# Second cross attention: form of the short tile's scores, place of the softmax sums, and place of one operand split

## The diff under test

- The scores of the short tile of 65 keys were two matmuls with 65 columns of weights for each pair. They become four with 64 columns, the form of the full tiles: two for the first 64 keys, two for the key that is left and 63 columns behind it (the next pair's keys, or zeros), whose results nobody reads.
- The sums ("z") of two pairs of heads followed the broadcast behind their outputs. They are now computed in one run with the outputs of the next two pairs, ahead of the broadcast; only the last ones of a batch stay behind the first broadcast of the next batch. GpSimd's sums have four buffers instead of two.
- The split of the first chunk: the high half's copy on ScalarE moves from ahead of the last pair's exponentials to the end of the batch's list; the low half on VectorE moves behind the first maximum of the next batch ("l").
- The list of the last batch is written anew with these steps. A small tile of maxima (`mx5`) lies elsewhere.

```diff
--- before.py
+++ after.py
@@ -102,7 +102,7 @@
     return jobs
 
 
-def attention(jobs, begins=False, ahead=True, ends=False):
+def attention(jobs, begins=False, ahead=True):
 
     jobs, order, begun = list(jobs), [], 0
 
@@ -141,66 +141,68 @@
     for pr in range(HP):
         outputs = [("o", pr // 2 - 1)] if pr % 2 == 0 and (pr or not begins) else []
         order.append(("s", pr))
-        if ends:
-            order += outputs
         fill(3.2)
         order.append(("m", pr))
-        if outputs and not ends:
+        if pr == 0:
+            order.append(("l", 0))
+        if outputs:
+
+            order += [("z", pr // 2 - 2)] if pr != 2 else []
             order += outputs
         else:
             fill(0.9)
         order.append(("b", pr))
-        order += [("z", g) for _, g in outputs]
+        if pr == 0 and outputs:
+            order.append(("z", -1))
         split()
-        if pr == HP - 1 and ahead:
-            order.append(("g", 0))
         fill(5.5 if outputs else 4.6, ("e", pr))
-    if ends:
-        order += [("o", HP // 2 - 1), ("z", HP // 2 - 1)]
+    if ahead:
+        order.append(("g", 0))
     return order + jobs
 
 
 LATE4 = [("w", t) for t in piece_tiles(KC - 1)]
 EARLY4 = projections()[:-len(LATE4)]
-FIRST4 = [("h", 0), ("q", 0)] + EARLY4[:-2] + [("g", 0)] + EARLY4[-2:]
+FIRST4 = [("h", 0), ("q", 0)] + EARLY4 + [("g", 0)]
 BATCH4 = [attention(LATE4 + EARLY4, begins=b == 0, ahead=b < B - 2) for b in range(B - 1)]
-CONTROL4 = "sohgq-mbpzeRNrEUA0C"
+CONTROL4 = "sohgq-mbpzelRNrEUA0C"
 
 
 
 
 LAST4 = [
     ("0", 0), ("p", (("w", 10), 7)),
-    ("s", 0), ("o", -1), ("w", 10), ("p", (("w", 11), 9)), ("m", 0), ("w", 11), ("b", 0), ("p", (("w", 12), 1)),
-    ("z", -1), ("e", 0), ("w", 12),
-    ("s", 1), ("0", 1), ("y", 0), ("m", 1), ("r", ("y", 0)), ("b", 1), ("R", 0), ("e", 1), ("y", 2), ("r", ("y", 2)),
-    ("s", 2), ("0", 2), ("n", 0), ("y", 1), ("r", ("n", 0)), ("R", 2), ("m", 2), ("r", ("y", 1)), ("o", 0), ("n", 2),
-    ("R", 1), ("b", 2), ("V", 0), ("n", 1), ("r", ("n", 2)), ("r", ("n", 1)),
-    ("s", 3), ("Q", (0, 0)), ("m", 3), ("r", ("V", 0)), ("z", 0), ("b", 3), ("K", (0, 2)), ("e", 2),
-    ("r", ("Q", (0, 0))),
-    ("s", 4), ("e", 3), ("r", ("K", (0, 2))), ("V", 1), ("m", 4), ("o", 1), ("b", 4), ("r", ("V", 1)), ("Q", (0, 2)),
-    ("s", 5), ("K", (0, 3)), ("r", ("Q", (0, 2))), ("r", ("K", (0, 3))), ("m", 5), ("Q", (0, 1)), ("b", 5),
...
+    ("s", 0), ("z", -2), ("o", -1), ("w", 10), ("p", (("w", 11), 9)), ("m", 0), ("w", 11), ("b", 0),
+    ("p", (("w", 12), 1)), ("z", -1), ("w", 12),
+    ("s", 1), ("y", 0), ("e", 0), ("m", 1), ("r", ("y", 0)), ("b", 1), ("y", 2), ("R", 0), ("r", ("y", 2)),
+    ("s", 2), ("n", 0), ("y", 1), ("e", 1), ("R", 2), ("0", 1), ("r", ("n", 0)), ("m", 2), ("r", ("y", 1)), ("R", 1),
+    ("o", 0), ("n", 2), ("b", 2), ("V", 0), ("n", 1),
+    ("s", 3), ("r", ("n", 2)), ("0", 2), ("r", ("n", 1)), ("Q", (0, 2)), ("m", 3), ("z", 0), ("r", ("V", 0)),
+    ("b", 3), ("Q", (0, 0)), ("r", ("Q", (0, 2))), ("e", 2),
+    ("s", 4), ("r", ("Q", (0, 0))), ("V", 1), ("e", 3), ("r", ("V", 1)), ("m", 4), ("o", 1), ("b", 4), ("e", 4),
+    ("Q", (0, 3)),
...
 ]
 RING4 = 3
 
@@ -519,11 +521,16 @@
         ln_words = LN.rearrange("p a d -> p (a d)")
         tops = ln_words[:, 1664:1792]
         mxb = ln_words[:, 1792:1920]
-        sums = [Z[:, 1, 1664 + s_ * P:1664 + (s_ + 1) * P].rearrange("p (r q) -> p r q", q=T) for s_ in range(2)]
+
+        CW_words = CW.rearrange("p c e -> p (c e)")
+        sums = [a.rearrange("p (r q) -> p r q", q=T) for a in (Z[:, 1, 1664:1792], Z[:, 1, 1792:1920],
+                                                              CW_words[:, 0:P], CW_words[:, P:2 * P])]
         ones = Z[:, 1, 1920:1952]
         added_halves = added[:, :].rearrange("p (r a q) -> p r a q", r=2, q=T)
-        sums_inv = view(free4 + 6144 + HP * MR, NC * T)
         short_keys = view(free4 + 6144, HP * MR, HP, MR)
+
+        short_words = view(free4 + 6144, HP * MR + T)
+        sums_inv = view(free4 + 6144 + HP * MR + T, NC * T)
 
         def at_half(t):
 
@@ -546,7 +553,7 @@
         qb5 = R3_words[:, 0:6144].rearrange("p (b a n) -> p b a n", a=HP, n=P)
         p5 = R3_words[:, 6144:7168].rearrange("p (a n) -> p a n", n=D)
         pt5 = R3_words[:, 7168:8192].rearrange("p (a n) -> p a n", n=D)
-        mx5 = CW[:, 0, 0:2 * HP].rearrange("p (a n) -> p a n", n=HP)
+        mx5 = vcols[:, 0:2 * HP].rearrange("p (a n) -> p a n", n=HP)
 
         def by_pair(v):
             return v.rearrange("p (a k) -> p a k", k=T)
@@ -732,12 +739,13 @@
                 inc(pool.tensor_tensor(added_halves[:, :, 0, :], added_halves[:, :, 0, :],
                                        added_halves[:, :, 1, :], ALU.add), "added4")
                 pool.wait_ge(sem("added4"), n + 3)
-                pool.wait_ge(sem("z4"), 4 * b + pr // 2 + 1)
-                inc(pool.tensor_tensor(sums[w], added_halves[:, :, 0, :], added_halves[:, :, 2, :], ALU.add),
+                if b or pr >= 4:
+                    pool.wait_ge(sem("z4"), 4 * b + pr // 2)
+                inc(pool.tensor_tensor(sums[pr % 4], added_halves[:, :, 0, :], added_halves[:, :, 2, :], ALU.add),
                     "added4")
                 pool.wait_ge(sem("added4"), n + 4)
                 pool.wait_ge(sem("e4"), exps + 3)
-                inc(pool.tensor_tensor(sums[w][0:MR], sums[w][0:MR],
+                inc(pool.tensor_tensor(sums[pr % 4][0:MR], sums[pr % 4][0:MR],
                                        p4_short[w].rearrange("p (r q) -> p r q", q=T), ALU.add), "sums4")
 
             for b in range(B - 1):
@@ -1161,8 +1169,10 @@
                         pe.wait_ge(sem("sub4"), 24 * b + 3 * x + 3)
                         for r in range(2):
                             rows = slice(64 * u + 32 * r, 64 * u + 32 * r + 32)
-                            pe.matmul(sc_half[u][0:MR, r, 6 * T:7 * T], short_keys[rows, x, :],
-                                      qb[rows, x, :], start=True, stop=True)
+                            for j in range(2):
+                                pe.matmul(sc_half[u][64 * j:64 * j + 64, r, 6 * T:7 * T],
+                                          short_words[rows, x * MR + 64 * j:x * MR + 64 * j + 64],
+                                          qb[rows, x, :], start=True, stop=True)
                         for a in range(6):
                             for j in range(2):
                                 for g in range(2):
@@ -1203,13 +1213,13 @@
                                                  start=t == 0, stop=t == MF)
                         inc(last, "pv4")
                     elif kind == "z":
-                        of, pairs = (b, x) if x >= 0 else (b - 1, HP // 2 - 1)
+                        of, pairs = (b, x) if x >= 0 else (b - 1, HP // 2 + x)
                         if x == 0:
                             pe.wait_ge(sem("ones4"), 1)
                         pe.wait_ge(sem("sums4"), 8 * of + 2 * pairs + 4)
                         for j in range(4):
                             last = pe.matmul(BK[3][j * HD:(j + 1) * HD, 256 + pairs * T:256 + (pairs + 1) * T], ones,
-                                             sums[j // 2][:, j % 2, :], start=True, stop=True)
+                                             sums[(2 * pairs + j // 2) % 4][:, j % 2, :], start=True, stop=True)
                         inc(last, "z4")
                     elif kind == "y":
 
@@ -1451,7 +1461,7 @@
             for n in range(RING4):
                 inc(dve.nop(), f"read4_{n}", 1 + (n < SKIP4))
             inc(dve.nop(), "o4_read")
-            inc(dve.nop(), "sub4", 3)
+            inc(dve.memset(short_words[:, HP * MR:], 0.0), "sub4", 3)
 
             def run4(steps, b, u):
                 at, before = at4(steps, b)
@@ -1478,8 +1488,8 @@
                         copied((kind, x), vals[u][0:n, x, :], lambda bk: bk[0:n, :])
                     elif kind == "h":
                         split_low(x)
-                    elif kind == "g":
-                        split_low(x, nxt + 1)
+                    elif kind == "l":
+                        split_low(x)
                     elif kind == "q":
                         evacuate(dve, "d", "q4", lambda i: (qt[:, i, :], bank("q4", i)[:, :]))
                     elif kind == "s":
```

## The computation

```python
H, D = (16, 32)
SCALE = 32 ** (-0.5)
q = (x @ Wq.T).reshape(B, N, H, D)
k = (y @ Wk.T).reshape(B, L, H, D)
v = (y @ Wv.T).reshape(B, L, H, D)
attn = jnp.einsum('bnhd,blhd->bhnl', q, k)
attn = jax.nn.softmax(SCALE * attn, axis=-1)
out = jnp.einsum('bhnl,blhd->bnhd', attn, v).reshape(B, N, C)
return out @ Wp.T + bp
```

## Where the time went without the edit

| what | before |
| --- | --- |
| time, median of 3 (us) | 1229.19 (1227.73 to 1231.67) |
| profiled execution, its time (us) | 1230.53 |
| its span (us) | 1228.8 |
| TensorE busy | 1148.2 us (93%) |
| VectorE, ScalarE, GpSimd busy | 50%, 35%, 26% |
| chain that ended last: share of TensorE | 78% |
| spread of the maximum (L1180) in that chain, no sums behind it | 0.22 us |
| TensorE's granted clock, 400 to 1044 us, in seven stretches of 92 us | 1.00, 1.00, 0.98, 1.00, 0.98, 1.00, 0.98 |
| TensorE busy in the same stretches (us of 92) | 91.23, 91.17, 90.41, 91.17, 90.41, 91.16, 90.41 |

### Profiler output for the unedited kernel

How to read it: one execution, slowest core, us unless ns; L and a number is a source line. 1 busy time by engine, 2 the same in 40 slices (tenths; PEclk the granted TensorE clock), 3 DMA queues, 4 the chain that set the end, 5 groups by cost and what they waited for, 6 DMA issues and landing times.

```text
span 1228.8 us, 34222 instructions
## 1 busy us (share of the span) xinstructions
PE 1148.2 (93%) x15680; PEld 853.1 (69%) x15680; DVE 619.9 (50%) x978; ACT 433.2 (35%) x824; POOL 320.0 (26%) x362
## 2 busy tenths in 40 slices
PE   6879979878799999999999999999999999999996
PEld 3434434368488788788788888788878878866573
DVE  2011159564512545645555554554555554576667
ACT  1010053124233433433433433533443533343543
POOL 0000000014000233334233424243333243362612
PEclk9989989989799999999999999999999999999999
DMA  9999981253101101101100200111110110230000
GB/s 352 359 416 326 386 325 65 92 184 122 61 18 57 36 20 58 36 19 37 57 19 24 71 19 24 36 36 32 46 37 19 57 37 19 84 122 2 20 1 35
DMA packets 38880, 115.68 MB, mean 94 GB/s; under 512 B 2504, under 2 KB 3016, under 8 KB 34640
## 3 DMA queue, kind: packets, MB, share of 16 engines
q1 hardware_dynamic: 38736, 113.50, 25.9%
HBM read 112.44 MB, written 1.05 MB: 92 GB/s over the span
## 4 chain that ended last, share of the span: by engine, by line
PE 78%; ACT 5%; SPq 5%; DVE 4%; DMA 4%; issue 2%; POOL 1%; DVEq 0%; POOLq 0%; ACTq 0%
PE SB L429 45%; PE SC L1171 6%; PE SB L420 5%; SPq L584 4%; PE SB L1201 4%; DMA R<-in_ctx_t 2%; PE SB L992 2%; PE SB L1237 2%; ACT R L1685 2%; PE SC L1180 2%; DMA R<-in_ctx 2%; PE SC L1164 1%; PE SB L1060 1%; PE SC L968 1%; PE SB L1048 1%
## 5 line engine op out<-in xcount | busy, mean ns | idle before, releaser
L1685 ACT COPY R<-SB 64x512 f32<-64x512 f32 (+1 forms) x224 | 116.4, 520 | 201.5 <-PE SB L429 199.7
L429 PE MATMUL SB<-high,whigh 128*128 128x512 f32 (+2 forms) x512 | 180.0, 352 | 1.0 <-ACT Z L442 1.0
L1488 DVE TENSOR_REDUCE LN<-SC 128x64 f32<-128x768 f32 x128 | 116.6, 952 | 125.9 <-PE SC L1171 125.9
L429 PE MATMUL SB<-high,wlow 128*128 128x512 f32 (+2 forms) x512 | 178.7, 349 | 0.0
L429 PE MATMUL SB<-low,whigh 128*128 128x512 f32 (+2 forms) x512 | 177.2, 346 | 0.0
L429 PE MATMUL SB<-wlow,high 128*128 128x512 f32 (+1 forms) x416 | 167.8, 403 | 0.0
L429 PE MATMUL SB<-whigh,high 128*128 128x512 f32 (+1 forms) x416 | 166.1, 399 | 0.0
L429 PE MATMUL SB<-whigh,low 128*128 128x512 f32 (+1 forms) x416 | 165.7, 398 | 0.0
L727 POOL TENSOR_TENSOR added<-Z 128x768 f32<-128x768 f32 x32 | 58.7, 1836 | 281.7 <-ACT Z L1717 281.7
L727 POOL TENSOR_TENSOR added<-LN 128x768 f32<-128x768 f32 x32 | 58.6, 1830 | 264.9 <-ACT LN L1717 264.9
L429 PEld LDWEIGHTS SB<-high,whigh 128*128 128x128 f32 x512 | 96.6, 189 | 13.6 <-issue 1.4
(11 more groups left out here) (224 smaller groups left out, 1823.2 us busy)
## 6 DMA issues: line engine op xcount, KB each, us to landing
R<-in_ctx_t SPq DMA_DIRECT2D x32, 1024.0 KB, 8.2
R<-in_ctx SPq DMA_DIRECT2D x8, 3072.0 KB
R<-in_ctx_t SPq DMA_DIRECT2D x16, 644.0 KB, 6.8
R<-in_f SPq DMA_DIRECT2D x4, 2048.0 KB, 15.5
R<-in_f SPq DMA_DIRECT2D x1, 8192.0 KB, 25.7
R<-in_ctx_t SPq DMA_DIRECT2D x12, 512.0 KB, 3.6
R<-in_Wk SPq DMA_DIRECT2D x3, 1024.0 KB, 10.5
R<-in_Wv SPq DMA_DIRECT2D x3, 1024.0 KB, 8.9
```

Of the source, the lines that this page charges most:

```text
L429: last = pe.matmul(out_, lhs[a][:, k, :], rhs[b][:, k, :], start=n == 0, stop=n == 3 * NC - 1)
L1488: inc(dve.tensor_reduce(tops[:, r * T:(r + 1) * T], sc_head[:, :, r, 0:6 * T].rearrange("p g (a q) -> p q g a", q=T), AX.XY, ALU.max), "ha ...
L1685: last = act.copy(keys[nu][64 * half:64 * half + 64, pairs, first * P:first * P + full], src[:, :, 0:full])
```

## Forecast, written ahead of the run

TensorE was taken to bound the stretch changed, running almost without pause in seven of eight batches. Boundary 8, clock 5, short tile 9 and sums 7 gave 29 us, taken slightly down for the last batch: 1202 us, range 1193 to 1212.

## Measured

Run time went down by 1.5%.

The changed kernel takes 1211.26 us (median of 4, 1209.3 to 1212.91) against 1228.46 us before in the same comparison: a ratio of 0.9854, 95% interval 0.9836 to 0.9872. Its profiled execution took 1212.91 us, with a span of 1211.1 us; TensorE is busy for 1131.0 us (93%), with 256 matmul records more than before (15936 against 15680).

What follows compares the result with a forecast made beforehand.

Steps and rivals of the forecast that it cites:

- the boundary's 8 us: At seven batch boundaries, moving the high half's copy behind the last key copies returns nearly all 8 us of TensorE's wait.
- The clock: After three boundary waits, fourteen projection matmuls take 4.75 us instead of 3.40; with the scores, some 5 us comes back.
- The short tile: Short tile's scores: four 32x64 matmuls cost about 0.1 us against 0.26, saving 0.15 us in 64 pairs, about 9 us.
- The sums: Sums inside the run of outputs take 0.12 us, not 0.25, and the spread 0.22, not 0.42; about 7 us saved.
- The last batch: Reordered throughout, its order waiting on VectorE, ScalarE and GpSimd by turns; counted as nothing, give or take 6 us.

## Afterwards

### Why the prediction was right, and what in it was wrong

The prediction said 1202 us, 27 us less, in a range of 1193 to 1212 us. The time fell by 17 us, to 1211 us: right in direction, and at the edge of the range.

**What made the kernel faster.** The seven full batches lost 20.2 us (677.6 to 657.4 us between their first scores). The main cause is time taken out of TensorE's stream of matmuls, 13.2 us: 7.2 us by the softmax sums, now computed inside the runs of outputs, and 6.0 us by the scores of the short tile of 65 keys, now in the form of the full tiles. Another 4.7 us came from a clock that no longer falls behind three batch boundaries. The remaining 2.3 us came from the split of the next batch's context into a high half (ScalarE) and a low half (VectorE), which stands elsewhere now.

These figures come from the traces, with the parts taken one after the other: the short tile alone brought the seven batches to 667.0 us (10.7 us, the clock's 4.7 us among them), the sums on top to 659.8 us (the changed kernel with the split put back), the split on top to 657.4 us. With the short tile alone changed the kernel took 1220.1 us against 1229.5; with the split alone moved 1219.3 us. These two can't be added up, as in the profiles either of them takes away the clock's falls.

**The step that failed: the boundary's 8 us.** At the start of a batch the first scores waited for key copies on ScalarE. The prediction held that putting ScalarE's 1.91 us copy of the high half behind the last key copies gives TensorE's whole wait back, and that VectorE's half of the split costs nothing, since VectorE waits then anyway. The first half was right: the 8.0 us wait for the key copies went. The second looked only at VectorE. At that moment GpSimd is at its last addition of the previous batch's sums, which TensorE needs behind the first broadcast of the maximum. VectorE's subtraction for the low half held it up: 2.38 us instead of 0.46, and TensorE waited 0.8 us at six boundaries, 4.8 us. So the split's move was worth 2.3 us in the seven batches instead of 8. With the subtraction cut in two, the first piece 1.26 us, the addition took 1.32 us and that wait was gone.

The holding-up goes by order. In the kernel with the split alone moved, GpSimd started 0.08 us ahead at one boundary and took 0.46 us, and 0.16 us behind at the next and took 2.44 us. The Trainium skill, page "SBUF — State Buffer", section "SBUF: two separate sides", has it so: VectorE and GpSimd share one pair of ports as an exclusive lock, a VectorE operation with two inputs in SBUF takes it against a GpSimd operation that reads SBUF, and whichever starts first keeps it for the whole instruction while the other blocks. The traces agree, with 0.46 us for the first and 2.44 us for the second; the subtraction reads both of its operands from SBUF.

**The clock.** The prediction put 5 us of slow clock down to the wait of 1.6 us ahead of it. In the profiles the 5 us came back, but its step holds only in part. With the split alone moved, the waits for the key copies went, and the falls with them, as predicted. With the short tile alone changed, the waits stayed (8.1 us, longest 1.6) and the granted clock behind them was 1.00, 2.4 GHz all the same; with the split put back into the changed kernel, the waits (8.0 us, longest 1.6) had no fall behind them either. In the kernel before the granted clock was 0.66 on average over 5 us behind the same waits, some of it at 1.2 GHz, at the same three boundaries in two profiles. So the wait of 1.6 us isn't enough by itself. What else decides it is open: the runs that lose the falls change the stream of matmuls or the waits, and none separates the two further.

**The short tile.** Predicted 0.15 us a pair of heads and 9 us; measured 0.11 us a pair, 6.0 us in the 56 pairs of the full batches. In the chain of work that ended last the pair's scores took 1.32 us instead of 1.44; the saving was taken too large by a third.

**The sums.** Predicted 7 us; measured 7.2 us, but the reading was wrong in part. That the sums would add about 0.12 us inside the run of outputs was right: sums and outputs take 0.25 + 1.45 = 1.70 us, 0.11 more than the outputs alone took (1.59). The broadcast of the maximum takes 0.42 us instead of the 0.22 us it takes elsewhere, and the prediction put the 0.20 us down to the sums behind it. It is still 0.42 us without them: the 0.20 us go with the outputs ahead of it, matmuls of 128 x 32. What came back instead was behind the sums: the projections after them move the end by 5.49 us instead of 5.68. That these 0.19 us are nearly the 0.20 us expected elsewhere is luck. The Trainium skill, page "TensorEngine Tiling (Array Packing)", section "Key Properties", says that a change of the tiling mode drains TensorE; the trace agrees, with 0.20 us where the form changes ahead of the broadcast.

**The last batch.** Counted as nothing, give or take 6 us; it lost 1.5 us. Part of it stands at the first outputs of the last batch, where TensorE waits for nothing that the profile shows; the kernel before has no such gap there. The chain of the changed kernel there:

```profile
1060.93 0.22 PE SB L1211 x16
1061.15 1.22 issue
1062.37 1.44 PE SB L1211 x88
```

The program has no semaphore wait at this place, between the second and the third of the 13 key tiles. The same gap (1.2 us) is in the kernel with the split put back. What TensorE waits for is open.

The sum, then: predicted 8 + 5 + 9 + 7 = 29 us. Measured in the traces: 2.3 for the split, 4.7 for the clock, 6.0 for the short tile, 7.2 for the sums, less 1.5 in the last batch and 1.1 ahead of the first scores, where the profiles differ by 6 us anyway: 17.6 us. The time lies 0.7 us inside the range, and with 4.7 and 7.2 us from steps that were right only in part, that it does is partly luck.

### What to carry to other kernels

Before an operation is put into an engine's idle time, look at what the other engines do in that window. Here a VectorE subtraction with two inputs in SBUF held up a GpSimd addition that takes 0.46 us by itself, wherever the addition started behind it; where the short addition started first, TensorE did not wait. When a wait is removed, ask which wait comes next on the same stretch: here 8.0 us at the keys became 4.8 us at the sums. A stretch at the lower clock is told apart from the wait ahead of it only by a run that keeps the wait.

### What the runs showed of the hardware

- GpSimd's addition of 65 x 128 elements took 0.46 us by itself and 2.38 to 2.55 us when it started 0.04 to 0.28 us behind a VectorE subtraction of 128 x 2048; it ended about 0.3 us behind it. Started 0.08 us ahead, it cost the subtraction 0.24 us (2.52 us instead of 2.28).
- Waits of TensorE of the same length (1.59 us) at the same boundaries had a granted clock of 0.66 over the next 5 us in one kernel, in two profiles, and of 1.00 in one profile of another that differs only in the form of the short tile's scores.
